# Cross-attention block on one core: first score group moved behind the key/value projection, key copies queued first, set-up work of the first periods reordered

### Which function is being tuned?

```python
# layer 0: softmax attention (16 heads of 16) and a feed-forward block of width 1024
qn = layer_norm(x, ln_q_g, ln_q_b)
q, k, v = heads(qn @ Wq + bq), heads(ctx @ Wk + bk), heads(ctx @ Wv + bv)
attn = softmax(q @ k.T / 4)
x1 = x + (attn @ v) @ Wo + bo
h = layer_norm(x1, ln_ff_g, ln_ff_b)
x2 = x1 + silu(h @ W1 + b1) @ W2 + b2
# layer 1: linear attention over the same context
q_phi, k_phi = elu(x2), elu(ctx)
kv = k_phi.T @ ctx
z = 1 / (q_phi @ k_phi.sum(0) + 1e-6)
out = layer_norm(x2 + (q_phi @ kv) * z) * gamma + beta
```

### Which lines change?

Four things are done.

- TensorE issues the first score group of entry a (tile 0, first half) right behind the key/value projection, ahead of the linear attention, in periods that have both an entry d and an entry f. DVE takes its maxima ahead of `residual_out`.
- SyncE issues the key copies of entry f ahead of the copies of entry a's maxima and ahead of the loads of entry g. The query copies stay behind the loads.
- The loads at the start are reordered: bq ahead of Wk and Wv, the small vectors and then Wo and W1 ahead of x and context of entry 1.
- In the first periods, the spreading of bv and of the feed-forward tilt goes from DVE to ACT; `w1_high` goes behind `maxT_hi` on ACT; `w1_low` goes behind `q_lo`, and `w2_low` behind `kv_lo`, on DVE.

```diff
@@ -246,17 +246,17 @@
             load_c(Batch(0, 0))
             load_columns(3, ln_q_g, gain_loaded)
             load_columns(4, ln_q_b, gain_loaded)
+            sp.dma_start(bq_row, bq.rearrange("(a d) -> a d", a=1)).then_inc(bq_loaded, 16)
             load_weight(wqkvo_in[:, 1], Wk, wkv_loaded)
             load_weight(wqkvo_in[:, 2], Wv, wkv_loaded)
-            sp.dma_start(bq_row, bq.rearrange("(a d) -> a d", a=1)).then_inc(bq_loaded, 16)
-            load_x(Batch(0, 1))
-            load_c(Batch(0, 1))
-            load_weight(wqkvo_in[:, 3], Wo, wo_w1_loaded)
-            load_weight(w1_in, W1, wo_w1_loaded)
             for i, v in ((2, bv), (5, ln_ff_g), (6, ln_ff_b)):
                 load_columns(i, v, dense_small_loaded)
             sp.dma_start(b1_row, b1.rearrange("(a d) -> a d", a=1)).then_inc(b1_loaded, 16)
             sp.dma_start(bo_row, bo.rearrange("(a d) -> a d", a=1)).then_inc(dense_small_loaded, 16)
+            load_weight(wqkvo_in[:, 3], Wo, wo_w1_loaded)
+            load_weight(w1_in, W1, wo_w1_loaded)
+            load_x(Batch(0, 1))
+            load_c(Batch(0, 1))
             load_weight(w2_in, W2, w2_loaded)
             for dst, v in ((b2_all, b2), (gamma_all, gamma), (beta_all, beta)):
                 sp.dma_start(dst[:], v.rearrange("(a d) -> a d", a=1).to_broadcast([P, D])).then_inc(rows_loaded, 16)
@@ -296,6 +296,8 @@
                                          ).then_inc(k_stacked, 16)
 
                 new = g is not None and not (isinstance(g.half, int) and g.half == 0)
+                if f is not None:
+                    copy_keys()
                 if a is not None:
 
                     for ready, part, src in ((maxT_hid, 0, maxT_hi), (maxT_split, 1, maxT_lo)):
@@ -305,10 +307,8 @@
                 if new:
                     load_c(g)
                     load_x(g)
-                if f is not None:
-                    copy_keys()
-                    if not is_first(f):
-                        copy_queries()
+                if f is not None and not is_first(f):
+                    copy_queries()
                 if e is not None:
                     store(e)
 
@@ -606,6 +606,8 @@
                         q_phi_columns(e, a)
                     up(0, [0])
                     project_kv(f, a, b)
+                    if d is not None:
+                        scores(a, b, e, 0, 0)
                     if e is not None:
                         linear_attention(e, b)
                     up(0, [1])
@@ -614,7 +616,8 @@
                 if a is not None:
                     if is_first(a):
                         pe.wait_ge(w1_set, 1)
-                    scores(a, b, e, 0, 0)
+                    if d is None or f is None:
+                        scores(a, b, e, 0, 0)
                     scores(a, b, e, 0, 1)
                 up(1, [1])
                 if b is not None:
@@ -668,6 +671,16 @@
         def _(act):
             def columns_hi(dst, bank):
                 return nc.scalar.copy(dst[:], X[:, bank].rearrange("p (k q) -> p k q", k=KD))
+
+            def spread_dense():
+                act.wait_ge(dense_small_loaded, DENSE_SMALL_COUNT)
+                act.wait_ge(ones_set, 1)
+                for k in range(KD):
+                    nc.scalar.activation(bv_wide[:, k], ones[:, 0:P], ACT.Identity, scale=cols[:, 2, k:k + 1])
+                act.wait_ge(ff_tilt_set, 2)
+                for k in range(KD):
+                    last = nc.scalar.activation(ff_tilt_wide[:, k], ones[:, 0:P], ACT.Identity, scale=tilt[:, 1, k:k + 1])
+                last.then_inc(dense_spread, 1)
 
             def wo_high():
                 act.wait_ge(wo_w1_loaded, 16 * 2)
@@ -746,6 +759,7 @@
                         x_high()
                         act.wait_ge(wq_set, 1)
                         nc.scalar.copy(wq_hi[:], wq_raw[:]).then_inc(wq_hid, 1)
+                        spread_dense()
                     act.wait_ge(kv_rows_ps, done(f))
                     wait(act, k_ps, number(f))
                     nc.scalar.copy(k_rows[:], X[0:LK, 3, 0:D]).then_inc(k_copied, 1)
@@ -773,7 +787,6 @@
                     normalise_x()
                 if a is not None and is_first(a):
                     w2_high()
-                    w1_high()
                 if not is_last(d):
                     gate(1)
                 hidden_hi(0)
@@ -791,6 +804,8 @@
                     act.wait_ge(maxT_ps, done(a))
                     wait(act, max_stacked, 16 * 2 * number(a))
                     nc.scalar.copy(maxT_hi[:], S[0:H * QT, 0, 0:P]).then_inc(maxT_hid, 1)
+                    if is_first(a):
+                        w1_high()
                 if b is not None:
                     act.wait_ge(shift2, done(b))
                     wait(act, hT_ps, number(b))
@@ -874,15 +889,11 @@
                 dve.wait_ge(wq_hid, 1)
                 V.tensor_tensor(wq_lo[:], wq_raw[:], wq_hi[:].bitcast(F32), ALU.subtract).then_inc(wq_split, 1)
 
-            def spread_dense():
+            def dense_tilt():
                 dve.wait_ge(dense_small_loaded, DENSE_SMALL_COUNT)
                 V.tensor_tensor(tilt[:, 1], cols[:, 6], cols[:, 5], ALU.subtract).then_inc(ff_tilt_set, 1)
-                for k in range(KD):
-                    V.tensor_scalar(bv_wide[:, k], ones[:, 0:P], cols[:, 2, k:k + 1], None, ALU.mult)
                 dve.wait_ge(ff_tilt_set, 1)
-                for k in range(KD):
-                    last = V.tensor_scalar(ff_tilt_wide[:, k], ones[:, 0:P], tilt[:, 1, k:k + 1], 1.0 / D, ALU.mult, ALU.mult)
-                last.then_inc(dense_spread, 1)
+                V.tensor_scalar(tilt[:, 1], tilt[:, 1], 1.0 / D, None, ALU.mult).then_inc(ff_tilt_set, 1)
 
             def wo_low():
                 dve.wait_ge(dense_hid, 1)
@@ -1067,16 +1078,23 @@
                     dve.wait_ge(xT_hid, done(f))
                     lo_part(xT_lo[:], bank(1), xT_hi[:]).then_inc(xT_split, 1)
 
+                def context_low():
+                    dve.wait_ge(cT_hid, done(f))
+                    lo_part(cT_lo[:], X[:, 0, 0:KD * LK].rearrange("p (k q) -> p k q", k=KD), cT_hi[:]).then_inc(cT_split, 1)
+
+                if f is not None and d is None:
+                    context_low()
                 if e is not None:
                     elu_x2(e, b)
                 elif b is not None:
                     attention_rows(b, 0)
                     attention_rows(b, 1)
                 if f is not None:
-                    dve.wait_ge(cT_hid, done(f))
-                    lo_part(cT_lo[:], X[:, 0, 0:KD * LK].rearrange("p (k q) -> p k q", k=KD), cT_hi[:]).then_inc(cT_split, 1)
+                    if d is not None:
+                        context_low()
                     if is_first(f):
                         set_up_query()
+                        dense_tilt()
                         x_low()
                         query_low()
                     if a is not None and is_first(a):
@@ -1091,11 +1109,11 @@
                     lo_part(qpT_lo[:], bank(1), qpT_hi[:]).then_inc(qpT_split, 1)
                 if b is not None:
                     attention_out(b)
-                    if is_first(b):
-                        w2_low()
                 if is_last(d):
                     hidden(d, 2)
                     last_hidden_lo(d, 0)
+                if d is not None and f is not None:
+                    maxima(a, 0, 0)
                 if e is not None:
                     residual_out(e)
                 if is_last(d):
@@ -1104,7 +1122,8 @@
                 if d is not None and not is_last(d):
                     hidden(d, 0)
                 if a is not None:
-                    maxima(a, 0, 0)
+                    if d is None or f is None:
+                        maxima(a, 0, 0)
                     maxima(a, 0, 1)
                 if d is not None and not is_last(d):
                     hidden(d, 1)
@@ -1117,8 +1136,6 @@
                                                       scalar=cols[:, 1, c:c + 1], in1=k_hi[:, c].bitcast(F32), op0=ALU.add,
                                                       op1=ALU.subtract)
                     last.then_inc(k_split, 1)
-                    if is_first(f):
-                        spread_dense()
                 if b is not None:
                     dve.wait_ge(wo_ps, done(b))
                     dve.wait_ge(x_bo_set, done(b))
@@ -1143,7 +1160,6 @@
                     lo_part(maxT_lo[:], S[0:H * QT, 0, 0:P], maxT_hi[:]).then_inc(maxT_split, 1)
                 if a is not None and is_first(a):
                     dense_rows()
-                    w1_low()
                 if a is not None:
                     dve.wait_ge(c_exped, done(a))
                     V.scalar_tensor_tensor(out=k_phi[:], in0=k_phi[:], scalar=-1.0, in1=cs[:, a.slot], op0=ALU.add,
@@ -1162,10 +1178,14 @@
                     lo_part(q_lo[:], bank(1), q_hi[:]).then_inc(q_split, 1)
                     if is_first(f):
```

(4 more changed lines are left out.)

### Where does the old version spend its time?

The page is one execution under the profiler, slowest core; times in us unless marked ns, Lnnn a source line. Parts: engine busy times, 40 slices in busy tenths (PEclk is TensorE's granted clock), DMA queues, the critical chain, the costliest instruction groups (busy, mean ns, idle before and its releaser), DMA issues.

```text
span 888.4 us, 21171 instructions
## 1 busy us (share of the span) xinstructions
PE 846.9 (95%) x7230; PEld 771.3 (87%) x7230; DVE 714.1 (80%) x1640; ACT 551.2 (62%) x1228; POOL 607.8 (68%) x949
## 2 busy tenths in 40 slices
PE   5859999999999999999999999999999999998985
PEld 3548999999999999999999999999999999998885
DVE  4667888888888888888888888888888888887765
ACT  3526666676666666666666676666667666665541
POOL 9234477677677776776777667776776776776765
PEclk9879999999999999999999999999999999999998
DMA  7333344332334433233444322334433133443001
GB/s 215 58 54 65 73 84 85 67 72 60 62 76 85 84 72 78 65 64 60 84 85 84 72 70 61 62 74 84 84 73 79 54 75 59 83 84 68 10 6 36
DMA packets 57680, 63.64 MB, mean 72 GB/s; under 512 B 8035, under 2 KB 45029, under 8 KB 57574
## 3 DMA queue, kind: packets, MB, share of 16 engines
q1 hardware_dynamic: 56870, 61.51, 33.2%
q10 hardware_dynamic: 704, 0.79, 0.7%
HBM read 15.87 MB, written 8.39 MB: 27 GB/s over the span
## 4 chain that ended last, share of the span: by engine, by line
PE 90%; DVE 4%; issue 2%; ACT 2%; POOL 1%; DMA 1%; SPq 0%; POOLq 0%; DVEq 0%; ACTq 0%
PE X L529 19%; PE X L439 19%; PE X L327 17%; PE S L545 7%; PE X L561 6%; PE S L455 6%; PE S L327 5%; PE X L369 4%; PE S L369 2%; PE X L385 1%; PE X L467 1%; POOL a_lo L1270 0%; PE S L352 0%; DMA cnT<-in_L_xattn_bq_dram 0%; POOL x_bo L1299 0%
## 5 line engine op out<-in xcount | busy, mean ns | idle before, releaser
L1270 POOL TENSOR_TENSOR a_lo<-act_f,a_hi 128x512 fp32r<-128x512 f32 x124 | 159.4, 1296 | 82.2 <-ACT a_hi L695 82.2
L828 ACT ACTIVATE probs_all<-S 120x512 f32<-120x512 f32 x256 | 137.9, 599 | 29.9 <-PE S L545 29.9
L439 PE MATMUL X<-hT_lo,w_hi 128*128 128x256 f32 x512 | 150.7, 294 | 1.4 <-DVE S L974 1.4
L529 PE MATMUL X<-w_lo,a_hi 128*128 128x256 f32 x512 | 145.5, 284 | 2.2 <-POOL a_lo L1270 1.5
L939 DVE TENSOR_REDUCE neg_max<-S 128x8 f32<-128x960 f32 x128 | 141.3, 1146 | 6.3 <-PE S L455 4.7
L439 PE MATMUL X<-hT_hi,w_lo 128*128 128x256 f32 x512 | 142.8, 279 | 0.0
L529 PE MATMUL X<-w_hi,a_hi 128*128 128x256 f32 x512 | 142.8, 279 | 0.0
L439 PE MATMUL X<-hT_hi,w_hi 128*128 128x256 f32 x512 | 142.8, 279 | 0.0
L529 PE MATMUL X<-w_hi,a_lo 128*128 128x256 f32 x512 | 142.8, 279 | 0.0
L701 ACT ACTIVATE late<-X 128x512 f32<-128x512 f32 x128 | 75.8, 592 | 99.8 <-PE X L439 99.8
L947 DVE SCALAR_TENSOR_TENSOR act_f<-late,X 128x512 f32<-128x512 f32 x128 | 87.2, 682 | 31.8 <-ACT late L701 30.2
(11 more groups left out here) (167 smaller groups left out, 2383.4 us busy)
## 6 DMA issues: line engine op xcount, KB each, us to landing
q_stack<-q_hi SPq DMA_DIRECT2D x62, 256.0 KB, 5.7
xs<-in_x_dram SPq DMA_DIRECT2D x32, 256.0 KB, 3.0
q_stack<-q_lo SPq DMA_DIRECT2D x31, 256.0 KB, 6.9
out_dram<-x_tiles SPq DMA_DIRECT2D x31, 256.0 KB, 2.1
k_stack<-k_hi SPq DMA_DIRECT2D x128, 60.0 KB, 2.6
cs<-in_ctx_dram SPq DMA_DIRECT2D x32, 120.0 KB, 2.2
k_stack<-k_lo SPq DMA_DIRECT2D x64, 60.0 KB, 2.5
act_f<-in_L_xattn_W_dram SPq DMA_DIRECT2D x1, 1024.0 KB, 7.6
```

The source lines that it names most:

```text
L439: last = nc.tensor.matmul(o, (w1_hi, w1_lo)[s][:, c, m * P:(m + 1) * P], (hT_hi, hT_lo)[v][:, c], start=(n == 0), stop=(n == len(parts) - 1))
L529: last = nc.tensor.matmul(X[:, 0, t * D:(t + 1) * D], (a_hi, a_lo)[s][:, u, lo:lo + P], (w2_hi, w2_lo)[v][:, 2 * u + i], start=(u == 0 and ...
L828: nc.scalar.activation(probs[:, 2 * p:2 * p + 2], S[0:LK, p % 4].rearrange("k (h q) -> k h q", h=2), ACT.Exp).then_inc(probs_set, 1)
L1270: G.tensor_tensor(a_lo[:, u], act_f[:, u], a_hi[:, u].bitcast(F32), ALU.subtract).then_inc(a_split, 1)
```

### What were the times without the change?

| | |
|---|---|
| time, median of 3 runs | 889.17 us (888.6 to 890.84) |
| time of the profiled execution | 890.26 us |
| its span | 888.4 us |
| TensorE matmul (PE) busy | 846.9 us, 95% |
| DVE busy | 714.1 us, 80% |
| POOL busy | 607.8 us, 68% |
| ACT busy | 551.2 us, 62% |
| chain that ended last | PE 90%, DVE 4%, issue 2%, ACT 2%, POOL 1%, DMA 1% |
| mean granted TensorE clock | 0.987 of full speed |

### Faster or slower?

Slower: a run takes 0.65% more time than it did.

| | before | after |
|---|---|---|
| time, median of 5 runs | 890.73 us (888.6 to 891.33) | 895.59 us (894.15 to 898.99) |
| ratio after to before | | 1.0065, 95% interval 1.005 to 1.0079 |
| span of the profiled execution | 888.4 us | 893.1 us |
| start of period 1 | 26.07 us | 22.32 us |
| start of period 2 | 45.34 us | 46.72 us |

The change made the kernel slower by 4.9 us. A period is taken to start with the first context transpose (L385) in the timeline. The profiled execution is 3.1 us ahead when period 4 starts, loses 0.256 us in each of the next 27 periods (6.9 us), and 0.8 us more in what is left, 4.6 us in all (894.85 us against 890.26 for the two profiled executions).

What follows compares the result with a forecast made beforehand. TensorE was taken to set the pace in the middle, busy 49.97 of 50 us, leaving gains only in the first three periods. 9.5 us won less 4.5 us lost, about 5 us, gave 884 us, range 875 to 892.

Steps and rivals of the forecast that it cites:

- won at the start: First three periods: about 8 us from four terms, perhaps 1 to 3 us more from the clock; 9.5 us taken.
- lost in the middle: Middle periods: moved scores wait for the attention output, 0.1 to 0.2 us in each of 29, 3 to 6 us; 4.5 taken.
- the spreads: Start: two DVE spreads, 1.13 and 1.00 us, ahead of the feed-forward tilt, fit into ACT's waiting time; about 2 us go.
- bq: Start: loading bq earlier, estimated to win 1 us.
- W1's high part: Start: its 1.87 us leave the chain ahead of the query's transposed copy; what follows comes forward as much; counted 1.9 us.
- the query copies: Start: taken for TensorE's 4.07 us wait ahead of entry 1's scores; with keys issued first, about 3 us go.
- the clock: Start: fewer gaps leave the granted clock higher, perhaps 1 to 3 us more won.
- The strongest way to the other side: Attention output wait costs 0.35 us in 29 periods, 10 us; half the start is lost; 895 us. Slower by over 0.3%: 0.16.
- W2's low part on DVE: Start, in the counter-case: this later set-up work on DVE gives back half of what the start wins.

### Why was the prediction wrong?

**The outcome.** 884 us was forecast with a range of 875 to 892 us, 5 us below the 889.17 us then known; 895.59 us was measured against 890.73 before. The forecast was a sum of 9.5 us won at the start and 4.5 us lost in the middle. With the early score group and its maxima put back alone, the kernel took 888.22 us, so it is 2.5 us won and 7.4 us lost. Of the 9.9 us between the forecast and the measured change, 7.0 us stand in the start and 2.9 us in the middle.

**The main cause.** In every middle period TensorE comes to the moved score group before DVE has written the attention output of the entry ahead, and without it the first two banks of S can't be overwritten. The output was written at 408.25 us, the first scores matmul started at 408.40, and in the old order the next matmul had started at 408.17. This is 0.22 of the 0.256 us by which the period grew, from 25.59 to 25.85 us; another 0.07 us passes until the linear attention, which in 26 periods started 0.97 us behind the last projection matmul, and 0.69 us behind it without the wait. That is 0.29 us in all, where the mean periods of the kernels with and without the wait differ by 0.27 us. TensorE sets the pace there, so all of it goes into the time: 6.9 us from period 4 to period 31. Two runs show it. With the group and its maxima back in their old place, all else as changed, the period was 25.60 us and the time 888.22 us. With the group left in the new place and the attention output written earlier on DVE, by an exchange of two steps of its list, the period was 25.58 us and the time 888.02 us.

**Middle, right mechanism, wrong size.** The prediction named this wait, put the attention output at 408.24 us, and took 0.1 to 0.2 us a period for it, 3 to 6 us. It knew that 0.3 us of the sequencer's time were at stake and guessed how much hides behind the last projection matmul. The rows of the kernel before settle half of it: this matmul is followed by the next one 0.23 us later (407.94 to 408.17), so only what lies behind 408.17 counts, 0.07 us up to the output at 408.24. The other part shows in the kernel after: from the output to the first scores matmul another 0.15 us pass (408.25 to 408.40). Together this is 0.22 us, 6.4 us in 29 periods, and 0.07 us more per period until the linear attention. With the output written earlier the new place itself costs nothing that could be measured.

**Start, the term that failed.** The prediction added 2 us for the spreads, 1 us for bq, 1.9 us for W1's high part, 3 us for the query copies and 1 to 3 us for the clock. The first four did leave the chain that ended last, but they were not worth their sum:

- Period 1 started 3.75 us earlier (22.32 against 26.07), but the first scores only 1.05 us earlier, at 28.71 against 29.76. TensorE waited 2.5 us there for the key copies of entry 0. These were issued only 1.31 us earlier (16.62 against 17.93), because they hang on the key projection and not on the spreads, and the last of them took 8.7 us to land against 6.7 us before, so that it landed about 0.7 us later than before (28.6 against 27.9). The query copies of the same entry, which ACT issues, had come forward by more, 2.03 us (18.04 against 20.07). In both kernels the key copies issued ahead of the first query copy landed within 2.7 us; those issued behind it took 4.6 and 6.7 us before, and 5.0, 6.9 and 8.7 us after. That the query copies are what slows them was not tested. The 2 us of the spreads came off the branch to the feed-forward tilt, and the branch to the keys then ended last.
- The copy of the maxima of entry 0 is issued behind six key copies. TensorE waited 3.2 us for it. With the reordered start alone this wait was 0.79 us, with the key copies first alone 1.7 us.
- Behind such waits the clock falls. In the kernel after, the matmuls that follow the 3.2 us wait ran at a granted clock of 0.50 from 40 to 44 us, the lower of the two levels, 1.2 GHz. The Trainium skill, "TensorE: Matmul & The Clock Gate", Part 1, says that the gate follows how busy the array has recently been and that activity releases it; the trace agrees.
- The expected 1 to 3 us from a higher clock do not show. In the two profiles the clock was lower than before from 25 to 35 us (0.83 against 1.00), but higher from 35 to 45 us (0.70 against 0.66) and from 45 to 60 us (0.86 against 0.77). Over whole executions it was not higher: its median was 0.984 in 7 executions with the score group put back, 0.982 in 10 with the attention output written earlier, and 0.987 in 22 of the kernel before.

The two parts of the start, run alone, took 887.16 us (a gain of 3.6 us) and 888.57 us (2.2 us); together they took 888.22 us (2.5 us). The prediction added gains of a chain in which one wait takes the place of another.

**A role not seen.** The prediction counted the key copies first only for the start. They are what allows the early scores in the middle: with the scores moved alone, the time was 951.01 us, above all because TensorE waited 44.2 us in 28 periods for query copies issued about 2 us later, and in seven periods the mean granted clock was 0.94 or less. The prediction checked one of the inputs of the moved scores, the free banks, and not the other, the stacked queries. In the kernel as changed this did no harm, since the two parts came together.

**The counter-case.** The strongest way to the other side was named as the full 0.35 us in 29 periods and half of the start given back, with 895 us. That is nearly what happened, with 0.26 us and three quarters of the start. The time agrees in part by luck: the start was to shrink through W2's low part on DVE, which no run shows, and it shrank through late copies and a clock that did not rise.

**What stays open.** The profile of the kernel after was 3.1 us ahead at the start of period 4. At the start of period 3 it was 3.6 us ahead (70.13 against 73.69 us), and three other profiled executions that have the same code up to there were 1.3 and 0.7 us ahead and 0.4 us behind. Their order is that of the mean granted clock of the execution: 0.986, 0.981, 0.979 and 0.975. So one profile measures this start to no better than about 4 us; the 2.5 us come from medians. How much of that scatter the clock makes, and how much the waits that go with it, was not separated. Why the moved scores take 0.07 us longer after the wait than without it stays open, and so does the longer period, by 0.06 us, with the group behind the linear attention.

### What carries over to other kernels?

Where one engine is busy all the time, an instruction may only be moved ahead of others if all that it waits for is there at its new place; list every one of its waits with the time at which each is fulfilled, for banks and for copies in flight alike, and set them against the start of the next matmul of the stream, not against its weight load. A gap of 0.2 us is worth nothing once and 6 to 7 us in 29 periods, and the row that shows it is an idle time of the weight loads, since the records of neighbouring matmuls overlap and hide it. Gains in a start-up chain are not added up: each needs the next wait behind it, above all a copy that hangs on another branch, or one behind others in one issue queue.

### What did the runs show of the hardware that had not been expected?

- An idle time of 0.47 us in the weight loads was a loss of 0.22 us in the stream of matmuls; the rest lay under a 512-column matmul, which the next one follows after 0.23 us.
- The copy of the queries' low part lands 6.9 us after its issue (256 KB, median). About 2 us in its issue time decided between 25.85 and 27.82 us a period. The Trainium skill, "DMA: Bandwidth & Descriptors", Rules for kernel authors, advises to issue a DMA early and to wait for it late; the run with the scores moved alone shows the price of moving only the wait.
- A key copy of 60 KB lands a median of 2.5 to 2.6 us after its issue. At the start, next to the query copies, it took up to 6.7 us in the kernel before and 8.7 us in the kernel after, so a copy issued 1.3 us earlier landed about 0.7 us later.
- With the scores moved alone, the seven periods of 29 to 31 us are those with a mean granted clock of 0.89 or 0.94; the others, most of them about 27.1 us, ran at 1.00. A wait of 2.57 us stood ahead of the clock's fall in the longest one. A wait of 2.23 us in a period of 28.0 us was followed by no fall, so the length of the wait alone does not decide it.
